# An attention and feed-forward sandwich on one core: the down projection, normalisation and residual of the last half batch in another order and other banks

### Which function is being tuned?

```
x = x + layernorm(attention(layernorm(x)))     # x: 16 x 1024 x 256, f32; softmax(Q K^T / 16) V
x = x + layernorm(ffn(layernorm(x)))
attention: qkv = x @ W_qkv.T + b_qkv           # W_qkv: 768 x 256
ffn:       h = silu(x @ wg.T) * (x @ wu.T)     # wg, wu: 768 x 256, int32 values times 1/127
           out = h @ wd.T                      # wd: 256 x 768
layernorm: (x - mean) / sqrt(var + 1e-5), over the last axis, no weights
```

### What was edited?

In the last half batch, `last_down` puts each of the four tiles in a bank of its own (6, 7, 0, 1), takes chunks 0 to 3 of tiles 0, 1 and 2 first, then chunks 4 and 5 of these, then all six of tile 3. ScalarE adds the constant `c2` to x ahead of the statistics (`last_bias`), and the mean is taken off the tile ahead of the scale: by ScalarE for tiles 0 to 2 (`last_centre`), by VectorE for tile 3 (`last_minus`), both into the buffer `zw`. GpSimd makes `rs4` alone, once for three tiles and once for tile 3. Two stores follow, of three tiles and of one. On VectorE the low part of chunk 5 comes ahead of the adding for pair 1 of half batch (15, 0). Apart from this, on TensorE `gate_up(t, 14, 0, 4, ...)` comes ahead of `attend(t, 15, 0, 2, ...)`.

```diff
--- before.py
+++ after.py
@@ -102,6 +102,7 @@
         st4, mv4, rs4 = sb("st4", [128, 4, 6]), sb("mv4", [128, 4, 2]), sb("rs4", [128, 4])
         c2 = sb("c2", [128, 4, 4])
         c4 = sb("c4", [128, 3, 4])
+        nm = sb("nm", [128, 3])
         ps = ctx.enter_context(nc.psum_tensor("S", [128, 8, 512], f32))
         TB = [ps[:, 4 + k, :] for k in range(2)]
@@ -127,13 +128,16 @@
         z_done, S_done, Y_done = sem("z_done"), sem("S_done"), sem("Y_done")
         pv_done, dn_done = sems("pv_done", 4), sems("dn_done", 2)
         gate_done, up_done = sem("gate_done"), sem("up_done")
+        last_dn = sem("last_dn")
         w_hi = sem("w_hi")
         xn_done, xh_done, zh_done, exp_done, ph_done = (sem(n) for n in ("xn_done", "xh_done", "zh_done", "exp_done", "ph_done"))
         oh_done = sems("oh_done", 2)
         yn_done, yh_done, silu_done, hh_done = (sem(n) for n in ("yn_done", "yh_done", "silu_done", "hh_done"))
         fin_done = sems("fin_done", 2)
-
+        last_x, last_shift = sem("last_x"), sem("last_shift")
+        last_st, last_nm, last_sub, last_out = sem("last_st"), sem("last_nm"), sem("last_sub"), sems("last_out", 2)
         v_step, w_lo = sem("v_step"), sem("w_lo")
         bq_copied, max_ready, pw_ready = sem("bq_copied"), sem("max_ready"), sem("pw_ready")
         sA_ready, attn_scaled, bias_ready, eps2_ready = sem("sA_ready"), sem("attn_scaled"), sem("bias_ready"), sem("eps2_ready")
@@ -147,6 +151,7 @@
         y_done, x1_done, hmul_done, hl_vector = sem("y_done"), sem("x1_done"), sem("hmul_done"), sem("hl_vector")
         ft_done, dst_pair = sems("ft_done", 2), sems("dst_pair", 2)
+        last_rs = sem("last_rs")
         const_done, g_step = sem("const_done"), sem("g_step")
         nb1_done, xn_pool, xl_done, zl_done, pl_done = (sem(n) for n in ("nb1_done", "xn_pool", "xl_done", "zl_done", "pl_done"))
         rs2_done, c2_done, nb3_done, yl_done, hl_done = (sem(n) for n in ("rs2_done", "c2_done", "nb3_done", "yl_done", "hl_done"))
@@ -160,6 +165,13 @@
         def cols(bank, n=128):
             return bank.rearrange("p (a b) -> p a b", b=n)
+        def last_tile(t):
+            return ps[:, (6, 7, 0, 1)[t], 0:D]
+        def last_at(t):
+            return zw[:, t // 2, (t % 2) * D:(t % 2) * D + D]
         wq_s = flat(hTh[0]).bitcast(f32).rearrange("p (c d) -> p c d", d=D)
         raw = [flat(t).bitcast(i32) for t in (hTl[0], hTh[1], hTl[1])]
@@ -268,6 +280,12 @@
             s.engine.dma_start(
                 out_d[b, :, :].rearrange("(p t) d -> p t d", t=NT)[:, 4 * g + 2 * pair:4 * g + 2 * pair + 2, :], X[k][:, pr, :]
             ).then_inc(stored[k], 16)
+        def store_last(s, part):
+            ts = (slice(0, 3), slice(3, 4))[part]
+            s.wait_ge(last_out[part], (3, 1)[part])
+            s.engine.dma_start(out_d[B - 1, :, :].rearrange("(p t) d -> p t d", t=NT)[:, 4 + ts.start:4 + ts.stop, :], X[3][:, ts, :]
+                               ).then_inc(stored[3], 16)
         def load_ffn(s, n):
             dram = (wg_d, wu_d, wd_d)[n]
@@ -407,6 +425,13 @@
             p.engine.tensor_tensor(out=c4[:, 1 + n % 2, pr], in0=c2[:, s, pr], in1=c4[:, 0, pr], op=ALU.subtract
                                    ).then_inc(c4_done[pair], 1)
+        def last_norm(p, part):
+            ts = (slice(0, 3), slice(3, 4))[part]
+            p.wait_ge(last_st, (3, 4)[part])
+            p.wait_ge(ft_done[0], 4 * B - 2)
+            p.wait_ge(ft_done[1], 4 * B - 2)
+            inv_std(p, rs4[:, ts], mv4[:, ts, 1], sc2[:, 5:6]).then_inc(last_rs, 1)
         def load_weights(a):
@@ -515,6 +540,21 @@
                 a.wait_ge(ft_done[pair], 2 * n + j + 1)
                 done = a.engine.activation(X[k][:, t, :], X[k][:, t, :], ACT.Identity, bias=c4[:, 1 + n % 2, t:t + 1])
             done.then_inc(fin_done[pair], 1)
+        def last_bias(a):
+            n = 2 * B - 1
+            a.wait_ge(c2_done, n + 1)
+            a.wait_ge(x1st_done, 4 * n + 4)
+            a.wait_ge(yn_done, 4 * n + 4)
+            for t in range(4):
+                a.engine.activation(X[3][:, t, :], X[3][:, t, :], ACT.Identity, bias=c2[:, n % 4, t:t + 1]).then_inc(last_x, 1)
+        def last_centre(a):
+            a.wait_ge(last_nm, 1)
+            a.wait_ge(zl_done, 4 * (B - 1))
+            for t in range(3):
+                a.engine.activation(last_at(t), last_tile(t), ACT.Identity, bias=nm[:, t:t + 1]).then_inc(last_shift, 1)
@@ -757,6 +797,38 @@
             for t in (2 * pair, 2 * pair + 1):
                 v.engine.scalar_tensor_tensor(out=X[k][:, t, :], in0=d_tile(t), scalar=rs4[:, t:t + 1], in1=X[k][:, t, :],
                                               op0=ALU.mult, op1=ALU.add).then_inc(ft_done[pair], 1)
+        def last_stats(v, *ts):
+            v.wait_ge(c4_done[0], 2 * B - 1)
+            v.wait_ge(c4_done[1], 2 * B - 1)
+            for t in ts:
+                v.wait_ge(last_dn, t + 1)
+                v.engine.bn_stats(st4[:, t, :], last_tile(t)).then_inc(st_done, 1)
+            first = [v.tick(st_done) for t in ts]
+            for t, k in zip(ts, first):
+                v.wait_ge(st_done, k)
+                v.engine.bn_aggr(mv4[:, t, :], st4[:, t, :]).then_inc(last_st, 1)
+        def last_mean(v):
+            v.wait_ge(last_st, 3)
+            scaled(v, nm[:, :], mv4[:, 0:3, 0], -1.0).then_inc(last_nm, 1)
+        def last_minus(v):
+            v.wait_ge(last_st, 4)
+            v.wait_ge(zl_done, 4 * (B - 1))
+            v.engine.tensor_scalar(last_at(3), last_tile(3), scalar1=mv4[:, 3, 0:1], scalar2=None, op0=ALU.subtract
+                                   ).then_inc(last_sub, 1)
+        def last_add(v, *ts):
+            v.wait_ge(last_rs, 1 + (ts[0] == 3))
+            for t in ts:
+                v.wait_ge(last_x, t + 1)
+                if t < 3:
+                    v.wait_ge(last_shift, t + 1)
+                else:
+                    v.wait_ge(last_sub, 1)
+                v.engine.scalar_tensor_tensor(out=X[3][:, t, :], in0=last_at(t), scalar=rs4[:, t:t + 1], in1=X[3][:, t, :],
+                                              op0=ALU.mult, op1=ALU.add).then_inc(last_out[t // 3], 1)
@@ -946,6 +1018,21 @@
                         (h[g][:, c, i * 128:(i + 1) * 128], w[:, :, c, :]) for c in cs
                         for h, w in ((hTh, Wh), (hTl, Wh), *(((hTh, Wl),) if three else ()))], cs[0] == 0, cs[2] == 5)
             done.then_inc(dn_done[pair], 1)
+        def last_down(t, three):
+            n, g = 2 * B - 1, 1
+            t.wait_ge(hmul_done, 6 * n + 5)
+            for i, cs in ((0, (0, 1, 2, 3)), (1, (0, 1, 2, 3)), (2, (0, 1, 2, 3)), (0, (4, 5)), (1, (4, 5)), (2, (4, 5)),
+                          (3, (0, 1, 2, 3, 4, 5))):
+                for c in cs:
+                    t.wait_ge(hh_done, 6 * n + c + 1)
+                    hl_wait(t, n, c)
+                done = passes(t, cols(last_tile(i)), [
+                    (h[g][:, c, i * 128:(i + 1) * 128], w[:, :, c, :]) for c in cs
+                    for h, w in ((hTh, Wh), (hTl, Wh), *(((hTh, Wl),) if three else ()))], cs[0] == 0, cs[-1] == 5)
+                if cs[-1] == 5:
+                    done.then_inc(last_dn, 1)
         block = ctx.enter_context(nc.Block())
@@ -1122,8 +1209,8 @@
             store(s, 14, 1, 1)
             store(s, 15, 0, 0)
             store(s, 15, 0, 1)
-            store(s, 15, 1, 1)
-            store(s, 15, 1, 0)
+            store_last(s, 0)
+            store_last(s, 1)
             for k in range(4):
                 s.wait_ge(stored[k], 32 * (B // 2))
@@ -1279,8 +1366,8 @@
             h_low(p, 15, 1, 3)
             d_norm(p, 15, 0, 1)
             h_low(p, 15, 1, 4)
-            d_norm(p, 15, 1, 1)
-            d_norm(p, 15, 1, 0)
+            last_norm(p, 0)
+            last_norm(p, 1)
         @block.scalar
         def _(engine):
@@ -1586,8 +1673,8 @@
             h_high(a, 15, 1, 4)
             h_high(a, 15, 1, 5)
             add_bias(a, 15, 0, 1)
-            add_bias(a, 15, 1, 1)
-            add_bias(a, 15, 1, 0)
+            last_bias(a)
+            last_centre(a)
         @block.vector
         def _(engine):
@@ -1890,12 +1977,14 @@
             d_stats(v, 15, 0, 1)
             h_mul(v, 15, 1, 4, 0)
             h_mul(v, 15, 1, 5, 2)
+            h_low(v, 15, 1, 5)
             d_add(v, 15, 0, 1)
-            h_low(v, 15, 1, 5)
-            d_stats(v, 15, 1, 1)
-            d_stats(v, 15, 1, 0)
-            d_add(v, 15, 1, 1)
-            d_add(v, 15, 1, 0)
+            last_stats(v, 0, 1, 2)
+            last_mean(v)
+            last_stats(v, 3)
+            last_minus(v)
+            last_add(v, 0, 1, 2)
+            last_add(v, 3)
         def second_part(t, three):
             gate_up(t, 0, 0, 0, 6, (ol_done[0], 2), (ol_done[1], 2), three)
@@ -2010,8 +2099,8 @@
             gate_up(t, 14, 0, 2, 2, (exp_done, 126), (exp_done, 126), three)
             gate_up(t, 14, 0, 3, 6, (silu_done, 169), (hmul_done, 169), three)
```

(5 more changed lines are left out.)

### What does the profiler show before the change?

How to read it: one execution, slowest core, us unless ns; L and a number is a source line. 1 busy time by engine, 2 the same in 40 slices (tenths; PEclk the granted TensorE clock), 3 DMA queues, 4 the chain that set the end, 5 groups by cost and what they waited for, 6 DMA issues and landing times.

```text
span 1369.5 us, 22379 instructions
## 1 busy us (share of the span) xinstructions
PE 1348.6 (98%) x7406; PEld 725.4 (53%) x7406; DVE 902.2 (66%) x2167; ACT 875.3 (64%) x1371; POOL 828.0 (60%) x1007
## 2 busy tenths in 40 slices
PE   8989999999999999999999999999999999999997
PEld 4445455554555555555554555545555555555554
DVE  7886565766766666666766657567666666656555
ACT  5667576666757577475766766567575774756644
POOL 4677384664837648475583846648376483745545
PEclk9999999999999999999999999999999999999999
DMA  8995482845638366382654737456382663716411
GB/s 211 200 181 131 78 155 78 137 110 104 135 89 155 73 130 140 70 169 72 121 132 78 154 80 137 108 101 138 87 155 76 123 138 78 139 55 119 90 40 56
DMA packets 437192, 158.29 MB, mean 116 GB/s; under 512 B 418129, under 2 KB 420433, under 8 KB 437074
## 3 DMA queue, kind: packets, MB, share of 16 engines
q1 hardware_dynamic: 436272, 156.03, 55.2%
q10 hardware_dynamic: 802, 0.79, 0.2%
HBM read 36.70 MB, written 16.78 MB: 39 GB/s over the span
## 4 chain that ended last, share of the span: by engine, by line
PE 88%; DVE 4%; SPq 2%; DMA 2%; issue 2%; POOL 2%; ACT 1%; ACTq 0%; POOLq 0%; DVEq 0%
PE S L765 88%; SPq L256 1%; DMA yTl<-yl 1%; DVE S L697 1%; DVE mxs L668 1%; DVE st L706 1%; POOL rs L305 0%; DVE st L650 0%; SPq L237 0%; POOL Pl L356 0%; POOL yl L383 0%; DMA xs<-in_L_attn_t 0%; SPq L262 0%; DVE st L724 0%; DVE X L719 0%
## 5 line engine op out<-in xcount | busy, mean ns | idle before, releaser
L466 ACT ACTIVATE P<-S,nmx,sc 128x1024 f32<-128x1024 f32 x128 | 153.7, 1201 | 282.1 <-DVE nmx L672 282.1
L734 DVE SCALAR_TENSOR_TENSOR hf<-S,sc,hf 128x512 f32<-128x512 f32 x192 | 141.9, 746 | 140.8 <-ACT hf L501 135.0
L668 DVE TENSOR_REDUCE mxs<-S 128x1 f32<-128x1024 f32 x128 | 156.0, 1219 | 118.3 <-PE S L765 118.3
L356 POOL TENSOR_TENSOR Pl<-P,Ph 128x1024 f16<-128x1024 f32 x96 | 204.6, 2132 | 35.4 <-issue 25.7
L765 PE MATMUL S<-xTh,zTh 128*128 128x512 f16 x512 | 194.1, 379 | 4.7 <-ACT P L466 2.2
L765 PE MATMUL S<-PTh,xh 128*128 128x512 f16 x512 | 194.1, 379 | 1.0 <-DVE hf L734 1.0
L765 PE MATMUL S<-xTl,zTh 128*128 128x512 f16 x512 | 194.0, 379 | 0.0
L765 PE MATMUL S<-PTl,xh 128*128 128x512 f16 x512 | 194.0, 379 | 0.0
L765 PE MATMUL S<-PTh,xl 128*128 128x512 f16 x512 | 194.0, 379 | 0.0
L765 PE MATMUL S<-xTh,zTl 128*128 128x512 f16 x512 | 193.6, 379 | 0.0
L301 POOL TENSOR_SCALAR rs<-mv,sc 128x2 f32<-128x2 f32 (+1 forms) x96 | 35.5, 370 | 231.4 <-DVE mv L710 191.7
(11 more groups left out here) (138 smaller groups left out, 2472.4 us busy)
## 6 DMA issues: line engine op xcount, KB each, us to landing
xs<-in_L_attn_t SPq DMA_DIRECT2D x32, 512.0 KB, 5.3
X<-in_L_attn_t SPq DMA_DIRECT2D x32, 512.0 KB, 4.5
out_x<-X SPq DMA_DIRECT2D x64, 256.0 KB, 2.9
PTh<-Ph SPq DMA_TRANSPOSE x128, 3.3
PTl<-Pl SPq DMA_TRANSPOSE x128, 3.3
hTl<-in_L_ffn_w_gate SPq DMA_DIRECT2D x1, 768.0 KB, 8.1
hTh<-in_L_ffn_w_up SPq DMA_DIRECT2D x1, 768.0 KB, 9.7
hTl<-in_L_ffn_w_down SPq DMA_DIRECT2D x1, 768.0 KB, 11.0
```

Of the source, the lines that this page charges most:

```text
L356: p.engine.tensor_tensor(out=Pl[:, m % 3, :], in0=P[:, m % 2, :], in1=Ph[:, m % 3, :], op=ALU.subtract).then_inc(pl_vector if i in PL_ON_V ...
L466: a.engine.activation(P[:, m % 2, :], ps[:, bank:bank + 2, :].rearrange("p a n -> p (a n)"), ACT.Exp, bias=nmx[:, c:c + 1], scale=sS, accu ...
L668: v.engine.tensor_reduce(mxs[:, c:c + 1], ps[:, bank:bank + 2, :].rearrange("p a n -> p (a n)"), axis=AX.X, op=ALU.max, negate=True).then_ ...
L734: v.engine.scalar_tensor_tensor(out=hf[:, n % 3, :], in0=ps[:, bank + 1, :], scalar=sc2[:, 4:5], in1=hf[:, n % 3, :], op0=ALU.mult, op1=AL ...
```

### How fast was the old version?

| | |
|---|---|
| time, median of 3 runs | 1371.56 us (1370.83 to 1371.71) |
| the profiled execution's own time | 1371.36 us |
| its span in the profile | 1369.5 us |
| TensorE matmul busy | 1348.6 us, 98% |
| VectorE, ScalarE, GpSimd busy | 902.2, 875.3, 828.0 us (66%, 64%, 60%) |
| TensorE in the chain that ended last | 88% |
| mean granted TensorE clock | 0.999 |
| last store: from issue to landing | 2.5 us |

### Did it help?

The edit hardly moved the run time (-0.25%).

| | before | after |
|---|---|---|
| time, median of 10 runs, same chip | 1371.63 us (1370.82 to 1372.37) | 1368.22 us (1367.19 to 1369.69) |
| span of the profiled execution | 1369.5 us | 1367.9 us |
| TensorE matmul busy | 1348.6 us | 1350.2 us |

The ratio is 0.9975, 95% interval 0.9966 to 0.9985: the kernel became 3.4 us faster. The profiled execution of after took 1369.69 us, the slowest of its ten, so the spans (1.6 us apart) show less than the medians do. The difference must be read from stretches with the same work in both traces, not from positions in the span.

A forecast was written before the change was run, and what follows sets the result against it. The prediction took TensorE (98% busy) to bound the kernel, so only its gaps and the tail count. Gains 0.98 + 2.9 - 0.1 = 3.8 us took 1371.56 to 1367.8 us, expected between 1366.9 and 1369.4.

The forecast's parts named there:

- The moved gate and up product fills a wait of 0.98 us, and the gain lasts: Middle, ahead of a value product's second half: 1.73 us of moved work fills TensorE's 0.98 us wait for VectorE; gain 0.98.
- The doubt about the transpose of y: Before batch 15's gate products: the transpose lands 0.05 us ahead; its chain should move along, so the 0.98 us gain lasts.
- The last products waited for the additions whose bank they reuse: Before the last 48 products: pair 1's adding, 1356.34 to 1357.21, held TensorE's first products; free banks start them at 1355.47.
- Chunks 4 and 5 of the hidden units come up late enough, and TensorE ends 1.88 us earlier: Last 48 products: chunks 4 and 5 come at 1358.10, last low part ready at 1357.87; TensorE ends at about 1360.90.
- The last store leaves 2.9 us earlier: Tail behind the last product: statistics, subtraction and four additions end near 1363.6; the store left at 1366.54 before.
- The larger store just ahead costs the last one perhaps 0.1 us: End of the kernel: the larger store just ahead of the last store delays it by perhaps 0.1 us.

### Why was the prediction right, and which terms were off?

**The main cause.** TensorE, which bounds the kernel, lost two waits: one of 1.1 us in the middle and one of 1.9 us ahead of its last 48 products. With the middle's order of products put back alone, the kernel took 1368.89 us; with the old order of chunks put back alone, 1369.86; with the old wait for a bank put back alone, 1369.51; the whole change took 1368.22, the kernel before 1371.63 (1371.2 to 1371.35 beside the experiments). The rewritten arithmetic in the tail is nearly nothing: with the old arithmetic behind the new down projection the kernel took 1367.96, though in the traces the new one has the last store issued 0.95 us sooner. The intervals of these ratios are 0.1% (1.4 us) to either side and partly overlap, so the attribution rests on the traces, where each wait is seen to go and to come back.

**The moved gate and up product fills a wait of 0.98 us, and the gain lasts.** Right in kind, a little low in size. The gap closed, and the stretch from there to the last down projection became 1.14 us shorter; with the order put back it was 1.10 us longer again. All five traces with the new order have this stretch at 83.2 to 83.3 us, both with the old one at 84.4. The doubt about the transpose of y, through which the last batch has to go, was unneeded: its chain over the other engines starts behind TensorE's work and moved with it, and TensorE stood there as long as before (4.2 us between products). The term was undersized by about 0.15 us because the idle time in the row counts from the modelled end of a matmul (0.38 us behind its start), while the next could have started after 0.22 us.

**The last products waited for the additions whose bank they reuse, not for GpSimd's low part as the row of the trace says.** Right. With that wait put back alone, in the new order of chunks, TensorE stood still for 1.68 us again and started 0.10 us behind those additions. Without it TensorE started 0.68 us before GpSimd had begun its low part.

**Chunks 4 and 5 of the hidden units come up late enough, and TensorE ends 1.88 us earlier.** Right: 1.90 us, and no new wait, with 0.22 us to spare. This needed both parts. From the last gate and up product to the last product it is 5.35 us with both and 7.25 us with neither. In free banks but with the old order of chunks TensorE ran six products and then waited 1.74 us for the low part of chunk 5, and it was 7.25 us again; in the new order with the old wait for a bank it was 7.18. The free banks removed the first of two waits that ended within 0.7 us of each other.

**The last store leaves 2.9 us earlier.** Right: 1.90 from TensorE and 0.96 behind it, 2.86 us. One tile's statistics instead of two, no wait for GpSimd's inverse deviation and no closing pass on ScalarE stand against a subtraction and two more additions on VectorE in the chain.

**The larger store just ahead costs the last one perhaps 0.1 us.** This is the term that was mis-sized: 0.7 us in the profiled execution. The last store follows the one of three tiles by 0.39 us on the same queue; its issue took 1.48 us instead of 0.33, and both landed after 3.2 us instead of 2.5. Issued from ScalarE's queue, with the same sizes and 0.41 us apart, both landed after 2.5 us, and the tail from the last product to the end fell from 6.75 to 6.08 us in the trace. The Trainium skill, in "DMA: Bandwidth & Descriptors", section "Issuing engines are not separate DMA queues", says that issuing from several engines saves only the sequencer's time for the issue, "which is usually small relative to the DMA itself". The trace agrees that the issue is shorter (0.37 against 1.48 us), but not that this is all: the larger store, issued in 0.33 us in both kernels, landed 0.7 us sooner too. In the medians nothing of the gain was seen (1368.26 us). The loss varies: in three other traces with the same pair of stores on one queue the last issue took 0.84, 1.10 and 1.35 us, the landing 2.6, 2.8 and 3.1. Counted from the last product to the end of the span, the loss was 0.2 to 0.7 us in the four, so the term was too small in each. But that the shared queue is the cause rests on one trace, and what the queue does in that time stays open.

**The sum.** Forecast were 0.98 + 2.9 - 0.1 = 3.8 us; the traces have 1.14 + 2.86 - 0.71 = 3.3, the medians 3.4. The gain in the middle was put too low by 0.15 and the loss at the last store too low by 0.6; the two errors took each other back in part, which is luck, and the time lay 0.4 us over the forecast, inside the range.

### What carries over to other kernels?

When a bounding engine waits, look for the second wait that ends just behind the first: free banks alone and a new order alone were each worth less than 0.1 us on TensorE, the two together 1.9 us. Take the named releaser of a wait on several semaphores as a suggestion, and check against the program what the first instruction really needs. At the end of a kernel, count up to the landing of the last store and not to its issue: with two stores 0.4 us apart on one queue the landing gave back 0.2 to 0.7 of the 0.96 us that the arithmetic ahead of them had saved. Two queues may be tried there; here the median showed no gain by them.

### What did the runs show of the hardware that was not expected?

Identical work ahead of the change took different times in different executions. The ten runs of the changed kernel span 2.5 us, and within them the time goes with the mean granted clock: 1367.2 to 1367.4 us in the three runs with 0.999, 1367.7 to 1369.1 in the six with 0.998, 1369.7 in the one with 0.997. It is no rule: with the last store on ScalarE's queue three runs with 0.997 took 1367.85 to 1369.01 us and one with 1.000 took 1368.23. In the trace the loss of clock lies in one place, far ahead of the change. Busy time by stretch of 1 us, changed kernel (columns: stretch, its length, busy TensorE, weight loads, VectorE, ScalarE, GpSimd, granted clock, DMA share, GB/s):

```profile
97.00:98.00 1.00, 0.76 (x4) 0.41 (x5) 1.00 (x5) 0.97 (x3) 1.00 (x1) 1.00 1.01 200
98.00:99.00 1.00, 1.00 (x4) 0.30 (x2) 0.89 (x2) 0.31 (x2) 1.00 (x2) 0.53 0.41 78
99.00:100.00 1.00, 1.00 (x4) 0.45 (x3) 0.00 (x0) 1.00 (x1) 1.00 (x1) 0.50 0.32 65
100.00:101.00 1.00, 1.00 (x4) 0.31 (x3) 0.00 (x0) 0.97 (x3) 1.00 (x2) 0.50 1.06 194
```

The same in the kernel before:

```profile
98.00:99.00 1.00, 1.00 (x6) 0.49 (x5) 0.96 (x2) 0.38 (x1) 1.00 (x2) 1.00 0.57 107
99.00:100.00 1.00, 1.00 (x6) 0.29 (x3) 0.04 (x1) 0.93 (x1) 1.00 (x1) 1.00 0.19 38
```

In both, TensorE stood still for 2.2 us just ahead, up to 97.2 or 97.4 us. In one the clock then fell to 0.50, which is 1.2 GHz of 2.4, for some 3 us; in the other it did not. The Trainium skill, in "TensorE: Matmul & The Clock Gate", Part 1, has the granted clock at one of two levels only; the rows agree, 0.50 and 1.00 in whole stretches. The products at half speed did not delay TensorE at once: at 101.8 us the changed kernel was level with the one before, because that one waited 1.79 us for a transpose at the same place. But 9 us later it waited for VectorE:

```profile
110.99 0.39 PE L837 MATMUL S<-yTh,Gh 128*128 128x512 f16 x1 [1.27 <-DVE zw L701]
```

Of the seven profiled executions, before and experiments included, the clock fell behind this standstill in four, and just these four have such a wait near 110 us (0.96 to 1.28 us). The other three have none. So the two go together; no run here changed the clock by itself, and it stays open whether one is the cause of the other. In three of the four the delay was gone by the last score product ahead of the change, which they reached at 1270.84 to 1271.13 us, those without the lower clock at 1270.81 to 1271.03. Only the changed kernel reached it at 1272.72, 1.7 us behind the one before. Besides the wait near 110 us it had four waits for transposes of y, 1.7 us together, where before had two, 0.9 us together. None of this belongs to the change, and a single pair of profiled spans (1.6 us apart) would have halved its effect.
